# Three fp32 product loops issued as two products on 64 output columns each, in a four-layer cross-attention kernel

### What is the reference?

```python
# layer 0: two cross attentions (16 heads of 128), then an MLP
h = _layer_norm(x, ln_mlp_scale, ln_mlp_offset)
h = gelu(h @ w_fc1 + b_fc1) @ w_fc2 + b_fc2            # fc1: 512 x 2048
...
# layer 1: context and latents as keys and values
q = latents @ q_w + q_b                                # tokens' queries
kv = concatenate([x, latents]) @ kv_w + kv_b           # tokens' keys are a part
attn = softmax(q @ k)
out = rmsnorm(attn @ v @ out_w + out_b + latents)
out = gelu(out @ mlp_w1 + mlp_b1) @ mlp_w2 + mlp_b2 + latents
...
# layer 2: 32 heads of 16, grouped keys
q = hidden @ Wq + bq
...
# layer 3: one head of 512
q, k, v = h @ w_q.T, ctx @ w_k.T, ctx @ w_v.T
out = h + alpha * (softmax(q @ k.T / sqrt(512)) @ v) @ w_o.T
```

### What does the change do?

A helper issues one product as two, on columns 0 to 63 and 64 to 127 of the stationary operand, each into its half of the output's partitions, with the same moving operand. Three loops call it: the up projections of both MLPs, the tokens' queries and keys of layers 1 and 2, and layer 3's projections. The sum over the four tiles, the order of the products, the waits and the semaphores stay as they are; the loads stay too.

```diff
+def by_columns(pe, out, stationary, moving, first, last):
+
+    for r in range(P // 64):
+        rows = slice(64 * r, 64 * (r + 1))
+        mm = pe.matmul(out[rows, :], stationary[:, rows], moving, start=first, stop=last)
+    return mm
...
                         for i in range(C):
                             for k in (2 * h, 2 * h + 1):
-                                mm = pe.matmul(to[i // 2][:, (i % 2) * SQ:(i % 2 + 1) * SQ], plain(name, k, i * P, P),
-                                               src(k), start=(k == 0 and i % 2 == 0), stop=(k == C - 1 and i % 2 == 1))
+                                mm = by_columns(pe, to[i // 2][:, (i % 2) * SQ:(i % 2 + 1) * SQ],
+                                                plain(name, k, i * P, P), src(k), k == 0 and i % 2 == 0,
+                                                k == C - 1 and i % 2 == 1)
...
                         for f in range(QH):
                             for k in range(C):
-                                mm = pe.matmul(up_banks[i % 2][:, f * SQ:(f + 1) * SQ], plain(f"m{m}up{i}", k, f * P, P),
-                                               feature(k), start=(k == 0), stop=(k == C - 1))
+                                mm = by_columns(pe, up_banks[i % 2][:, f * SQ:(f + 1) * SQ],
+                                                plain(f"m{m}up{i}", k, f * P, P), feature(k), k == 0, k == C - 1)
...
                         for k in range(C):
-                            mm = pe.matmul(to[:, 0:SQ], plain(name, k, i * P, P), feature(k), start=(k == 0),
-                                           stop=(k == C - 1))
+                            mm = by_columns(pe, to[:, 0:SQ], plain(name, k, i * P, P), feature(k), k == 0, k == C - 1)
                     mm.then_inc(s["lat_done"], 1)
```

### Where does the old version spend its time?

How to read it: one execution, slowest core, us unless ns; L and a number is a source line. 1 busy time by engine, 2 the same in 40 slices (tenths; PEclk the granted TensorE clock), 3 DMA queues, 4 the chain that set the end, 5 groups by cost and what they waited for, 6 DMA issues and landing times.

```text
span 423.0 us, 8112 instructions; the slowest of 8 cores (421.1 to 423.0 us)
## 1 busy us (share of the span) xinstructions
PE 406.9 (96%) x2923; PEld 356.1 (84%) x2923; DVE 256.1 (61%) x566; ACT 232.8 (55%) x564; POOL 83.8 (20%) x142
## 2 busy tenths in 40 slices
PE   6999999999998999999999999999999999899897
PEld 6779999998997888989999989997767987666796
DVE  2657675666678465766656745573694672887421
ACT  4565574555566455554645754463594552897310
POOL 0703351331433032422312322001002201000000
PEclk9999999999999999999999999999999999999999
DMA  7899996444344244343534223679513389800000
GB/s 181 222 279 283 242 348 225 155 181 151 124 151 174 74 139 137 132 143 132 155 138 150 101 100 132 192 263 322 215 48 91 132 258 270 289 2 2 2 0 23
DMA packets 15543, 67.26 MB, mean 159 GB/s; under 512 B 1752, under 2 KB 2840, under 8 KB 9232
## 3 DMA queue, kind: packets, MB, share of 16 engines
q1 hardware_dynamic: 11058, 58.77, 42.4%
q10 hardware_dynamic: 4446, 7.97, 6.6%
HBM read 66.50 MB, written 0.23 MB: 158 GB/s over the span
## 4 chain that ended last, share of the span: by engine, by line
PE 85%; ACT 5%; DVE 4%; DMA 3%; issue 1%; POOL 0%; ACTq 0%; DVEq 0%
PE bank_proj L251 11%; PE bank_proj L253 11%; PE bank_proj L252 11%; PE bank_proj L629 6%; PE bank_o L661 5%; PE bank_x L251 4%; PE bank_x L253 3%; PE bank_x L252 3%; PE bank_o L691 3%; PE bank_s L691 3%; PE bank_t L646 2%; DMA raw<-in_ctxT 2%; PE bank_o L802 2%; ACT ps L1101 2%; PE bank_s L782 2%; PE bank_t L782 2%
## 5 line engine op out<-in xcount | busy, mean ns | idle before, releaser
L1204 DVE TENSOR_TENSOR piece_low<-raw,piece_high 128x512 fp32r<-128x512 f32 x100 | 71.5, 738 | 10.2 <-ACT piece_high L940 10.2
L1597 POOL TENSOR_SCALAR p<-p,rinv 112x376 f32<-112x376 f32 x32 | 39.2, 1226 | 161.5 <-DVE rinv L1304 161.5
L940 ACT CAST piece_high<-raw 128x512 fp32r<-128x512 f32 x100 | 59.6, 621 | 3.8 <-DMA raw<-in_block 1.8
L251 PE MATMUL bank_proj<-ctxT_high,piece_high 128*128 128x376 f32 (+1 forms) x144 | 48.8, 339 | 2.3 <-DVE ctxT_low L1310 1.4
L252 PE MATMUL bank_proj<-ctxT_low,piece_high 128*128 128x376 f32 (+1 forms) x144 | 48.2, 335 | 0.0
L253 PE MATMUL bank_proj<-ctxT_high,piece_low 128*128 128x376 f32 (+1 forms) x144 | 48.2, 335 | 0.0
L251 PE MATMUL bank_proj<-vblock_high,ctxT_high 128*126 128x512 f32 (+1 forms) x120 | 46.6, 388 | 0.7 <-DVE vblock_low L1204 0.4
L253 PE MATMUL bank_proj<-vblock_high,ctxT_low 128*126 128x512 f32 (+1 forms) x120 | 45.9, 383 | 0.0
L252 PE MATMUL bank_proj<-vblock_low,ctxT_high 128*126 128x512 f32 (+1 forms) x120 | 45.8, 381 | 0.0
L978 ACT ACTIVATE kT_high<-bank_proj,cols 128x375 fp32r<-128x375 f32 x32 | 18.3, 572 | 40.4 <-PE bank_proj L253 40.4
L1204 DVE TENSOR_TENSOR vblock_low<-raw,vblock_high 128x512 fp32r<-128x512 f32 x38 | 31.2, 828 | 12.0 <-ACT vblock_high L940 12.0
(11 more groups left out here) (236 smaller groups left out, 864.4 us busy)
## 6 DMA issues: line engine op xcount, KB each, us to landing
raw<-in_block SPq DMA_DIRECT2D x32, 1024.0 KB, 6.3
qraw<-in_qw ACTq DMA_DIRECT2D x29, 256.0 KB, 3.7
raw<-in_m0up SPq DMA_DIRECT2D x4, 1024.0 KB, 5.0
raw<-in_m1up SPq DMA_DIRECT2D x4, 1024.0 KB, 7.8
raw<-in_block SPq DMA_DIRECT2D x8, 256.0 KB, 4.7
row<-in_rows SPq DMA_DIRECT2D x8, 224.0 KB, 10.7
raw<-in_l1q SPq DMA_DIRECT2D x1, 1024.0 KB, 9.2
raw<-in_l1kl SPq DMA_DIRECT2D x1, 1024.0 KB, 6.6
```

What stands on the lines that cost most here:

```text
L251: pe.matmul(out, sh, mh, start=first, stop=False)
L940: nc.scalar.copy(split_piece(u)[0], raw_piece(u)).then_inc(w_high, 1)
L1204: nc.vector.tensor_tensor(low, raw_piece(u), high, ALU.subtract).then_inc(w_split, 1)
L1597: nc.gpsimd.tensor_scalar(p[:, n % 2, 0:SKB], p[:, n % 2, 0:SKB], rinv[:, n % 2:n % 2 + 1], None, ALU.mult).then_inc(p_normed, 1)
```

### How fast was the old version?

| | before |
|---|---|
| median of 3 runs | 424.94 us (424.54 to 425.07) |
| the profiled execution's own time | 424.9 us |
| its span on the slowest core (core 2) | 423.0 us |
| spans of all cores | 421.1 to 423.0 us |
| granted TensorE clock, all cores | 0.999 to 1.000 |
| TensorE busy (PE) | 406.9 us, 96% of the span |
| weight loads busy (PEld) | 356.1 us, 84% |
| VectorE, ScalarE, GpSimd busy | 61%, 55%, 20% |
| share of the chain that ended last | PE 85%, ACT 5%, DVE 4%, DMA 3%, issue 1% |

### Did it help?

Change in run time: -0.8%.

| | before | after |
|---|---|---|
| median | 424.83 us, 4 runs (424.54 to 425.07) | 421.39 us, 4 runs (420.72 to 421.91) |
| ratio | 1 | 0.992 (95% interval 0.9908 to 0.9933) |
| the profiled execution, its span | 424.9 us, 423.0 us | 420.72 us, 418.9 us |
| median span of the eight cores | 421.6 us | 417.2 us |

A forecast was written before the change was run, and what follows sets the result against it. The prediction took TensorE to bound the kernel almost everywhere, at the pace of weight loads. Saving 4 to 8 ns on each of 448 passes gave 1.9 to 3.7 us, some 2 on the chain: 422.9 us, range 419.5 to 425.6.

The forecast's parts named there:

- TensorE bounds where the change acts: Nearly whole kernel: TensorE is busy 96% of the span and holds 85% of the chain of waits.
- Whole passes go at the pace of their weight loads: Touched loops: 111.2 ns a pass follows the 128-column weight load, about 109 ns at 0.85 ns a column, not the token columns.
- Loads one behind another, so that halving does not halve anything: Split products: serial loads cost the same per column, so only what is lost between two passes can go; 103 to 107 ns a pair.
- The row that was to measure the pace: Weighing of values, 32 columns a pass: 31 steps in 0.80 us, 25.8 ns each, giving 103 ns for 128 columns.
- The term for the pass: Three touched loops: 4 to 8 ns saved on each of 448 passes, 1.9 to 3.7 us.
- four fifths on the chain: About four fifths of the saving reaches the chain, some 2 us, since loads fill the DMA engines in the up projections.
- Slower, at 6 ns for each added pass: Touched loops: 448 added passes each cost 6 ns in load or issue, pair above 111 ns, kernel 427 us; slower's chance 0.15.

### Why was the prediction right on the time, and wrong on what sets the pace?

**The cause.** A plain fp32 product with 128 columns of weights and 112 of tokens took 111.7 ns a pass, the same as with 56 of tokens, near the 109 ns estimated for its weight load. As two on 64 columns each, a set (the two passes that take the place of one) takes 96 ns, near the 93 estimated for the tokens' columns (46.7 ns for 56 more), since the two halves load and multiply side by side, their passes 7 ns apart. There are 448 sets, 448 x 15.7 ns is 7.0 us, and 3.4 us of it arrive: 424.83 to 421.39 us. The time lies in the forecast's range by luck: the gain on the passes was put at a half to a quarter of what it was, and losses that the sum did not have took half of it back.

**TensorE bounds where the change acts: right.** With the up projections alone split, the kernel took 422.37 us, and with all but them 422.92 us. Each stage that holds the split products became shorter, by 0.9 to 1.2 us, and only layer 2 hardly at all (39.9 to 39.8 us), as there TensorE waits for the softmax: the wait after the last queries grew from 0.20 to 0.48 us. Core 0, the stretch of TensorE's order in the kernel before and then in the changed one:

```profile
362.30 0.43 PE L765 MATMUL bank_proj<-k_high,qs_high 32*112 32x378 f32 x3 [0.20 <-DVE nms L1391]
```

```profile
358.36 0.43 PE L773 MATMUL bank_proj<-k_high,qs_high 32*112 32x378 f32 x3 [0.48 <-DVE nms L1399]
```

**Whole passes go at the pace of their weight loads: right.** In products added behind the kernel's end, a whole pass took 110 ns with 56 columns of tokens, 111 with 112 and 143 with 168. Loads of 32, 64 and 128 columns last 110, 137 and 192 ns, 0.85 ns for each column more, which is an estimated 109 ns for 128; the measured 111.7 from start to start is 2 to 3 ns more. That the load sets the pace rests on this nearness and on the tokens' columns making no difference up to 112; no run changed the loads alone.

**Loads one behind another, so that halving does not halve anything: wrong.** This is the step that failed. It gave 103 to 107 ns a set and 1.9 to 3.7 us on all sets; no run shows the 107, and in its place the runs showed 96. Two halves with 56 columns of tokens took 61 ns a set, where loads in series would take 109 by the same 0.85 ns a column. In the trace of the changed kernel the loads of the two halves start 6 to 7 ns apart, their passes 7 ns apart, and the next pair 89 ns later: they run side by side. From 112 columns of tokens on, the columns are then the bound: an estimated 93 ns by the 46.7 for 56 more, and 96 measured, for a pair as for a pass on one half alone.

**The row that was to measure the pace was read too closely.** The weighing of values, 32 passes on 32 columns in 0.91 us, was taken as 31 steps and a last one of 0.11 us, which gives 103 ns a set. By the starts in the same trace, the 32 passes begin within 0.72 us, a set of four about every 96 ns but for a first step of 120, and the next whole pass starts 0.19 us behind the last: the 0.91 us holds that last step, and it is 0.19 us and not 0.11. So the pace of 96 ns was there to be read before the change. Even with it the sum would have missed the time: 7.0 us less is about 418 us, where 421.39 was measured, as what follows was not in it.

**The change between whole products and halves: missing from the sum.** One whole product and one split one in turn, behind the kernel's end, took 0.75 us, against 0.42 us at their own paces: 0.33 us for going to halves and back. In place it is the same size. Core 0's order on TensorE around the third block of up projections (start us, us), before:

```profile
273.33 0.39 PE L253 MATMUL bank_x<-piece_high,qs_low 128*112 128x512 f32 x1
273.56 3.72 PE L691 MATMUL bank_o<-featT,raw 128*128 128x112 f32 x32
277.05 0.46 PE L251 MATMUL bank_x<-piece_high,qs_high 128*112 128x512 f32 x1
277.35 0.40 PE L252 MATMUL bank_x<-piece_low,qs_high 128*112 128x512 f32 x1
```

and after:

```profile
272.01 0.39 PE L253 MATMUL bank_x<-piece_high,qs_low 128*112 128x512 f32 x1
272.33 3.29 PE L260 MATMUL bank_o<-featT,raw 128*64 128x112 f32 x64
275.55 0.49 PE L251 MATMUL bank_x<-piece_high,qs_high 128*112 128x512 f32 x1
275.87 0.40 PE L252 MATMUL bank_x<-piece_low,qs_high 128*112 128x512 f32 x1
```

From the last whole pass ahead to the second behind it was 4.02 us and is 3.86 us: 0.16 us gained, where 32 sets at 15.7 ns less promise 0.50. The first half starts 0.32 us after the whole pass ahead of it, where the whole one started 0.23 us after. The six such blocks in the two MLPs (twice two up projections lie together) gained 0.66, 0.16, 0.17, 0.84, 0.15 and 0.16 us where 4.0 were promised: about 1.9 us given back, 1.6 by the MLPs' stages. The 0.84 is the block whose entry lies behind a wait. The view of the helper's line says it in another way: TensorE's idle time in front of split products for which the profile names nothing that it waited for is

```profile
  issue: 2.9, 8
```

2.9 us in 8 places, and in front of the same products in the kernel before it was 1.2 us in 3. What TensorE does in the 0.33 us no run shows. In layers 1 and 3 the split products mostly follow a wait or, in layer 1, the scores, which are themselves on parts of the array (32*112, L773), and there most arrived: 0.9 of 1.0 us (64 sets) and 1.2 of 1.5 us (96 sets).

**From 4.6 us in the stages to 3.4 us in the time.** The time is that of the slowest core. In the changed kernel's profiled run core 2 is the slowest, 418.9 us against a median of 417.2. The stretches of core 2 in layer 2 (us, PE busy, granted clock, DMA share, GB/s):

```profile
357.00:361.00 4.00, 3.37 (x54) 1.00 1.03 359
361.00:366.00 5.00, 4.33 (x48) 0.66 0.81 301
366.00:371.00 5.00, 4.91 (x80) 1.00 0.01 3
```

The granted clock goes down to 0.50 for a part of the middle stretch (0.50 from 363 to 365 us), just after TensorE waited 0.48, 0.37 and 0.45 us between short pieces of work. Layer 2 takes 40.8 us on this core, 39.8 on core 0, which has the same three waits and keeps its clock. Each of the four runs has one or two cores with a mean clock of 0.992 to 0.998, and in three of the four such a core is the slowest. In the two kernels with that wait of 0.48 us (the changed one and the one with all but the up projections split) 11 of 80 spans of a core have a mean clock of 0.991 to 0.998; in the three without it (the kernel before, the up projections alone, and the changed kernel with two products put into the wait) it is 6 of 232. With the two products in it the time was 420.54 us, 0.9 less, with intervals that overlap. So the lower clock comes more often with the wait, but without it too; that the wait brings it, and how much of the 1.2 us it costs, stays open. Part of it is the chance by which one of eight cores is late: the time up to the first up projection, with no split product in it, moved by -0.6 to +1.1 us, by core, from one kernel to the other.

**The sum.** The forecast was 422.9 us and the kernel took 421.39. The term for the pass was too small by a factor of two to four (7.0 us in place of 1.9 to 3.7). Of the 7.0 us, 1.6 went in the MLPs on changes of kind and 0.4 in layers 1 and 3, 0.4 in layer 2, and 1.2 between the stages and the time of the slowest core, none of them in the sum; 3.4 us are left. The forecast's "four fifths on the chain" was put down to DMA filling the up projections; that loss did not appear: the DMA engines of core 0 were busy 0.73 and 0.77 of the two MLPs before and 0.81 and 0.80 after, and inside them TensorE waits for no load, before or after.

**Slower, at 6 ns for each added pass: did not come with halves.** By the forecast's own terms it is also priced too high: 448 x 6 ns is 2.7 us, which makes 425.6 us of the forecast's 422.9 and not 427. With four products on 32 columns the kernel did get slower, 431.79 us, but by something else: a set still took 96 ns, and TensorE stood twice on each core, for 1.8 and 2.9 us on one of them, each time with a load of instructions on its way, and the clock fell after the second (0.979 to 0.992 in the mean on the eight cores of the profiled run).

### What carries over to other kernels?

A short fp32 product that waits for its 128-column weight load gains from being issued as two on 64 columns with the same moving operand, in turn, as long as many such products stand together: here 15.7 ns a set against 0.33 us for each change from whole products and back, so blocks of some 21 sets are the break-even (an estimate from these two numbers), unless a wait hides the entry, as at the block that gained 0.84 us. Two parts were enough: four had the same pace and added waits for instructions. Before a pace is worked out from a short run of passes, take it from start to start inside the run, or measure what the step to the next kind of pass costs, by two runs of different length.

### What did the runs show of the hardware?

- Whole passes of 128 x 128 fp32 weights take 112 ns from start to start for 56 as for 112 columns of tokens; a set in halves 58 and 96 ns, in quarters 49 and 96 ns.
- Passes on the two halves start 7 ns apart and run side by side, as do their loads of 137 ns; a pass on one half alone takes the same 96 ns as the pair.
- A load also hides behind a product on the same 64 columns: on one half a pass started every 96 ns, and a load of 137 ns as often.
- Alternating whole and split products costs 0.33 us a round.
- With 1,792 split passes in place of 896 TensorE stood for 1.6 to 3.1 us twice on each core, and each time went on 1.2 to 1.6 us after a 16 KB load of the instruction queue had landed.
- A wait of TensorE of 2.8 us was followed by granted clocks of 0.73 and 0.59 in the ten microseconds behind it, though TensorE was then 85% and 100% busy; one of 1.8 us on the same core was not followed by a fall.
